# Three-layer attention recommender on one core: second layer's value products in 64x64 tiles, residual in four products, fewer waits, and placing instructions moved back

## The chip, the cores and the metric

The kernel runs on one core of a Trainium2 chip, in fp32 (its largest products in fp32r halves). The metric is the time of one execution on the device, in microseconds (us): 1217.41 us before the change, as the median of three runs (1216.84 to 1217.72).

## The reference: what is computed

```python
ids = x + OFFSETS                       # x: 2048 examples, 24 fields
e = emb_table[ids]                      # [2048, 24, 128]
att = e
for l in range(3):                      # 3 attention layers, 2 heads of 64
    Q = (att @ Wq[l]).reshape(B, F, H, dh)
    K = (att @ Wk[l]).reshape(B, F, H, dh)
    V = (att @ Wv[l]).reshape(B, F, H, dh)
    probs = softmax(einsum('bfhd,bghd->bhfg', Q, K), axis=-1)
    out = einsum('bhfg,bghd->bfhd', probs, V).reshape(B, F, E)
    att = out + att
att_out = att.reshape(B, F * E) @ final_w
h = relu(e.reshape(B, F * E) @ W1 + b1)
h = relu(h @ W2 + b2)
return sigmoid(att_out + sigmoid(h @ W3 + b3))
```

## The kernel before, in words

The kernel is written engine by engine: each engine has its own program, and semaphores tie them. The 2048 examples go in rounds of 64 (GS, NI = 32 rounds); a round has two pairs of 32 examples (PS). The activations lie transposed, with the 128 embedding values on the partitions and the examples' fields on the free axis. Wq and Wk of a layer are multiplied ahead into one matrix a head, so that the "keys" product (keys_product, L430) gives what the scores need in one go; it is done in fp32r, as high x high, low x high and high x low, six products of 384 columns a head.

A round is six steps. Step k works on layer LASTL - k % 3: the steps k = 0 and 3 on layer 2 (the last), k = 1 and 4 on layer 1 (the second), k = 2 and 5 on layer 0 (the first), each for one pair. The layers of a pair are a round apart: layer 1 in round i works on the examples of round i - 1. Rounds 0 to 2 are written out, 29 rounds run in a hardware loop (Fori(3, NI)), and two more end it.

TensorE's part of a step (step, in L468 to L494) is, in order:
- k % 3 = 1: out_product of layer 1 for the pair of three steps ago (L372), the product of values and probabilities. Then scores of the pair one step back, here layer 2's.
- k % 3 = 2: scores (layer 1's), at k = 5 the small dense product dnn_product (L422), then out_product of layer 0 (L365).
- k % 3 = 0: scores (layer 0's), then mark_products: the residual times the final weights (L402, 8 products) and the values' marks (L410, 8 products), then turn_rows (L465), which turns six blocks of newly gathered embedding rows.
- Then each step's keys for its own pair: head 0, in layers 0 and 1 the first half of the values product (L450), head 1, and the second half of the values.

scores (L386) is 32 products in tiles of 32 columns. out_product has two forms, chosen by HALVES (L61), the tuple of layers that have the first one. For layers in it (layer 0) the probabilities' block matrix holds two examples' 32x32 blocks in each half of 64 partitions, and the product is done in 64x64 tiles: 32 products of 48 columns for a pair. For layer 1 the block matrix holds four examples over all 128 partitions, and it takes 16 products of 128 x 64 weights and 96 columns. An fp32 product is two passes, and the profile counts passes: 64 and 32.

The other engines: ScalarE copies the values (L600), splits off the high part of a pair's input (L591, high_part), copies the residual and the marks out of PSUM (L643, L648), the turned rows (L607), the fields for the dense product (L614) and the keys (L624), and takes the exponentials (L636). VectorE takes the row maximum of the scores (L725), centres them (L730), adds the out product to the layer's input (add_out: L739 for a layer in HALVES, two additions of 128x384, L746 for the other, one of 128x768), normalizes and transposes the probabilities (L763 to L774), sums the marks (L781 to L790) and makes the low part (L755, low_part). SyncE moves the transposed probabilities into the block matrix in four DMAs a pair (L291). GpSimd gathers the embedding rows by indirect DMA (L322).

A product's wait can stand on the product itself, on a register instruction of TensorE's sequencer ahead of it, or on a semaphore instruction of its own. The waits of scores are keys_copied of its layer, then centred_done of the pair before (VectorE is done with scores_ps). An out product waits for its blocks' DMAs (blocks_done), its values (values_copied), and for what has to leave out_ps (att_done, e_copied, marks_copied).

At the start TensorE runs PAGE_FILL = 96 semaphore increments (L497), ahead of the first wait of its program: they only move the rest of the program to another place in its instruction memory. Then it turns x (L502), from which the gathers' indices are made, and the weights (L506, L507), and forms the joined weights (L516).

## Time and profile before

| | us |
|---|---|
| median of three runs | 1217.41 (1216.84 to 1217.72) |
| profiled execution, own time | 1214.83 |
| profiled execution, span of the trace | 1213.0 |
| TensorE matmuls busy | 1157.3 (95%) |
| VectorE busy | 895.9 (74%) |
| ScalarE busy | 891.6 (73%) |
| GpSimd busy | 393.1 (32%) |
| mean granted TensorE clock | 0.988 of full |

The span runs from the first to the last instruction in the trace; the run's own time also holds what lies around it. In rows of the timeline the first number is the start in us from the span's start, the second the time to the end of the last instruction of the group; the ends of TensorE's matmuls are modelled, so this text takes the distance from one group's start to the next one's start as what a group costs.

### The profile page before, as it was taken

The numbers are of one execution on the slowest core, as the hardware profiler recorded it, in microseconds if no ns is written. First come the engines' busy times: TensorE is split into PE (matmuls) and PEld (weight loads), VectorE is DVE, ScalarE is ACT, GpSimd is POOL, SyncE is SP. The second block draws the span as 40 slices with busy tenths as digits, with TensorE's granted clock in tenths as the row PEclk, the third lists the DMA queues.
The fourth block names the chain that finished last, engine by engine and source line by source line (L and its number), as shares of the span: only waits on it lengthen the run. The fifth ranks groups of instructions, "written<-read, shape, count | busy, mean of one in ns | idle before, by whom it ended". The sixth has DMA issues, their size and how long they took to land.

```text
span 1213.0 us, 62174 instructions
## 1 busy us (share of the span) xinstructions
PE 1157.3 (95%) x26847; PEld 1058.3 (87%) x26847; DVE 895.9 (74%) x1629; ACT 891.6 (73%) x1459; POOL 393.1 (32%) x424
## 2 busy tenths in 40 slices
PE   2689999999999999999999999999999999999985
PEld 2589989999999999999999999999999999999974
DVE  2357777788778778877877887787788778778864
ACT  2467777877877787787778778777877877787753
POOL 4624324323332432333243233334323332332000
PEclk9799999999999999999999999999999999999998
DMA  2112212211211221121122112112211211221110
GB/s 64 54 48 59 57 43 56 56 43 52 61 48 49 55 56 43 52 61 50 48 54 56 43 52 61 47 48 56 56 43 52 61 48 48 56 56 43 26 29 10
DMA packets 42685, 60.64 MB, mean 50 GB/s; under 512 B 18432, under 2 KB 20120, under 8 KB 42652
## 3 DMA queue, kind: packets, MB, share of 16 engines
q1 hardware_dynamic: 30364, 34.96, 11.3%
q0 software_dynamic: 12288, 25.19, 7.8%
q8 instruction: 27, 0.44, 0.2%
q14 instruction: 6, 0.05, 0.0%
HBM read 26.53 MB, written 0.01 MB: 22 GB/s over the span
## 4 chain that ended last, share of the span: by engine, by line
PE 93%; DVE 3%; issue 2%; DMA 1%; SPq 0%; POOL 0%; ACT 0%; DVEq 0%; POOLq 0%
PE keys_ps L430 35%; PE values_ps L450 19%; PE scores_ps L386 13%; PE out_ps L372 8%; PE out_ps L365 6%; PE out_ps L465 4%; PE values_ps L410 3%; PE values_ps L422 2%; PE out_ps L402 2%; DMA blocks<-probsT 1%; SPq L291 0%; DVE low L755 0%; POOL rows L322 0%; DVE probsT L774 0%; DVE row_max L725 0%
## 5 line engine op out<-in xcount | busy, mean ns | idle before, releaser
L322 POOL DMA_INDIRECT rows<-in_L_rec_emb_table_dram,ids_now x384 | 366.9, 955 | 650.5 <-PE out_ps L465 550.5
L624 ACT COPY keys<-keys_ps 128x768 f32<-128x768 f32 x384 | 306.9, 799 | 143.4 <-PE keys_ps L430 141.6
L450 PE MATMUL values_ps<-wv_sb,input 128*128 128x128 f32 x2048 | 277.8, 279 | 0.4 <-ACT values L600 0.4
L450 PEld LDWEIGHTS values_ps<-wv_sb,input 128*128 128x128 f32 x2048 | 262.6, 192 | 11.1 <-ACT values L600 11.1
L725 DVE TENSOR_REDUCE row_max<-scores_ps 128x16 f32<-128x384 f32 x192 | 106.5, 555 | 192.3 <-PE scores_ps L386 192.3
L430 PE MATMUL keys_ps<-high,mT_high 128*128 128x384 f32 x768 | 229.6, 380 | 13.7 <-DVE low L755 13.7
L430 PE MATMUL keys_ps<-low,mT_high 128*128 128x384 f32 x768 | 198.5, 340 | 0.3 <-issue 0.3
L430 PE MATMUL keys_ps<-high,mT_low 128*128 128x384 f32 x768 | 198.6, 340 | 0.0
L755 DVE TENSOR_TENSOR low<-input,high 128x768 fp32r<-128x768 f32 x192 | 178.4, 930 | 6.0 <-ACT high L591 6.0
L636 ACT ACTIVATE probs<-centred 128x384 f32<-128x384 f32 x192 | 101.0, 526 | 101.6 <-DVE centred L730 101.6
L386 PE MATMUL scores_ps<-keys,input 128*32 128x48 f32 x12288 | 170.8, 208 | 0.0
L600 ACT COPY values<-values_ps 128x512 f32<-128x512 f32 x256 | 149.7, 585 | 27.0 <-PE values_ps L450 15.1
L386 PEld LDWEIGHTS scores_ps<-keys,input 128*32 128x32 f32 x12288 | 144.8, 110 | 28.2 <-ACT keys L624 13.3
L591 ACT CAST high<-input 128x768 fp32r<-128x768 f32 x192 | 160.6, 837 | 0.9 <-DVE input L739 0.4
L430 PEld LDWEIGHTS keys_ps<-high,mT_high 128*128 128x128 f32 x768 | 121.6, 193 | 23.5 <-DVE low L755 15.7
L430 PEld LDWEIGHTS keys_ps<-low,mT_high 128*128 128x128 f32 x768 | 141.6, 191 | 0.0
L430 PEld LDWEIGHTS keys_ps<-high,mT_low 128*128 128x128 f32 x768 | 140.9, 191 | 0.4 <-issue 0.4
L730 DVE TENSOR_TENSOR centred<-scores_ps,row_max 128x384 f32<-128x384 f32 x192 | 107.0, 557 | 6.6
L614 ACT COPY e_fields<-input 128x384 f32<-128x384 f32 x128 | 108.9, 902 | 0.0
L372 PEld LDWEIGHTS out_ps<-blocks,values 128*64 128x64 f32 x2048 | 87.1, 137 | 19.3 <-issue 19.3
L774 DVE STREAM_TRANSPOSE probsT<-probs 128x512 f32<-128x512 f32 x128 | 91.1, 711 | 15.7
L372 PE MATMUL out_ps<-blocks,values 128*64 128x96 f32 x2048 | 99.0, 250 | 3.1 <-DMA blocks<-probsT 3.0
(91 smaller groups left out, 1068.6 us busy)
## 6 DMA issues: line engine op xcount, KB each, us to landing
blocks<-probsT SPq DMA_DIRECT2D x512, 64.0 KB
rows<-in_L_rec_emb_table_dram,ids_now POOLq DMA_INDIRECT x384, 2.5
w_sb<-in_L_rec_W_dram SPq DMA_DIRECT2D x1, 384.0 KB
x_int<-in_r_x_dram SPq DMA_DIRECT2D x1, 192.0 KB, 2.6
wq_sb<-in_L_rec_Wq_dram SPq DMA_DIRECT2D x1, 192.0 KB
wk_sb<-in_L_rec_Wk_dram SPq DMA_DIRECT2D x1, 192.0 KB
wv_sb<-in_L_rec_Wv_dram SPq DMA_DIRECT2D x1, 192.0 KB
cst<-consts_dram SPq DMA_DIRECT2D x1, 145.5 KB, 2.8
```

The costliest lines, as they stand in the source:

```text
L322: nc.gpsimd.indirect_dma_start(out=rows[:, s * GPS + k, :], out_offset=None, in_=emb_table, in_offset=bass.IndirectOffsetOnAxis(ap=ids_now ...
L372: last = nc.tensor.matmul(out_ps[h * DH:(h + 1) * DH, c, t * QB * F:(t + 1) * QB * F], values[:, lay, jt, h * DH:(h + 1) * DH], blocks[lay ...
L386: last = nc.tensor.matmul(scores_ps[q * Q:(q + 1) * Q, 0:G * F].rearrange("p (h j g) -> p h j g", h=H, j=JT)[:, :, jt, :], inputs[lay][:, ...
L430: last = nc.tensor.matmul(keys_ps[:, h, c, 0:HALF], m_part[:, lay, h, :], in_part[:, k % 2, c * HALF:(c + 1) * HALF], start=(n == 0), stop ...
L450: last = nc.tensor.matmul(values_ps[:, (jt % TV) * E:(jt % TV + 1) * E], inputs[lay][:, p, jt * QB:(jt + 1) * QB, :].rearrange("p b f -> p ...
L591: nc.scalar.copy(high[:, k % 2, :].rearrange("p (b f) -> p b f", b=PS), inputs[lay][:, p, :, 0:F]).then_inc(high_done[lay], 1)
L600: nc.scalar.copy(values[:, lay, part * TV:(part + 1) * TV, :].rearrange("p t e -> p (t e)"), values_ps[:, :]).then_inc(values_copied[lay], 1)
L614: nc.scalar.copy(e_fields[:, :, s * SB:(s + 1) * SB], inputs[0][:, s // 2, s % 2 * SB:(s % 2 + 1) * SB, 0:F].rearrange("p b f -> p f b")). ...
L624: nc.scalar.copy(keys[:, h, :, :].rearrange("p b f -> p (b f)").rearrange("p (c n) -> p c n", c=2), keys_ps[:, h, :, 0:HALF]).then_inc(key ...
L725: nc.vector.reduce_max(row_max[:], sc, axis=AX.X).then_inc(maxed[lay], 1)
L730: nc.vector.tensor_tensor(centred[:], sc, row_max[:].unsqueeze(2).to_broadcast([P, G, F]), ALU.subtract).then_inc(centred_done[lay], 1)
L755: nc.vector.tensor_tensor(low[:, k % 2, :].rearrange("p (b f) -> p b f", b=PS), inputs[lay][:, p, :, 0:F], high[:, k % 2, :].rearrange("p ...
```

## The change

It does five things.

1. **HALVES = (0, 1).** Layer 1's out product takes the form that layer 0's has: 32 products of 64x64 weights and 48 columns in place of 16 of 128x64 and 96. With it layer 1's block matrix gets half as wide, and VectorE's add_out for layer 1 becomes two additions of 128x384 in place of one of 128x768.
2. **The residual in four products.** residual_ps is out_ps[:, 0, 0:192] and no longer 96 columns in each of two banks, so L402's 8 products of 96 columns become 4 of 192. Two new semaphores (residual_done, residual_copied) take its part of marks_done and marks_copied, and its waits for att_done stand ahead of the step's scores (residual_ready).
3. **Fewer waits and increments.** keys_copied is raised once a pair and no longer once a head, e_copied and fields_done once for two groups, values_copied is split into values_half and values_copied. In the loop scores no longer waits for centred_done, nor L372's place for att_done. A small class (Body) keeps the register values that are computed for wait counts, so that each is computed once a round. Of TensorE's instructions in the loop that only count, wait or branch 21 are left of 39. The loop has 1713 instructions before (each pass is a weight load and a matmul) and 1791 after: 64 passes more for the two pairs' out products, 16 fewer for the residual, so 96 instructions more, less 18.
4. **PAGE_FILL = 186, and placed after the weights' transposes.** The 96 increments at the start go. In their place are 46 one-column products (of 4 instructions each) and 2 increments behind L507, ahead of the turning of the final weights.
5. **Round 0 in another order.** In round 0 alone ("late") a step does both heads' keys first, then waits for and does the out product, then both halves of the values.

```diff
-    HALVES = (0,)
-    PAGE_FILL = 96
+    HALVES = (0, 1)
+    PAGE_FILL = 186
...
-        residual_ps = out_ps[:, :, HALF:HALF + JT // 2 * F]
+        residual_ps = out_ps[:, 0, 0:JT * F]
...
             def out_ready(i, k):

                 lay, p = at(k)
-                pe.wait_ge(blocks_done[lay], count(i, k) * BLOCK_DMAS)
-                pe.wait_ge(values_copied[lay], count(i, k) * 2)
+                pe.wait_ge(blocks_done[lay], count(i, k, BLOCK_DMAS))
+                pe.wait_ge(values_copied[lay], count(i, k))
+
                 earlier = full_before(i, k)
-                if earlier:
+                if earlier and (isinstance(i, int) or k % L != 1):
                     pe.wait_ge(att_done[at(earlier[1])[0]], count(*earlier))
...
                     if turns(i0, k0):
-                        pe.wait_ge(e_copied, i0 * NSET + turns(i0, k0)[-1] + 1)
-                    if there(i0, k0):
-                        pe.wait_ge(marks_copied, count(i0, k0) * 2)
+                        pe.wait_ge(e_copied, times(i0, 2, k0 // L + 1))
+                    elif there(i0, k0):
+                        pe.wait_ge(residual_copied, count(i0, k0))
                 pe.sem_inc(out_free, 1)
...
             def scores(i, k):
                 lay, p = at(k)
-                pe.wait_ge(keys_copied[lay], count(i, k) * H)
+                pe.wait_ge(keys_copied[lay], count(i, k))
                 earlier = before(i, k)
-                if earlier:
+                if earlier and isinstance(i, int):
                     pe.wait_ge(centred_done[at(earlier[1])[0]], count(*earlier))
...
-            def mark_products(i, k):
-
-                lay, p = at(k)
+            def residual_ready(i, k):
+
                 i1, k1 = back(i - 1, k + 1, 0)
                 pe.wait_ge(att_done[LASTL - 1], count(i1, k1))
                 done = full_before(*back(i, k, 2))
                 pe.wait_ge(att_done[at(done[1])[0]], count(*done))
+
+            def mark_products(i, k):
+
+                lay, p = at(k)
                 by_quad = inputs[lay][:, p, :, 0:F].rearrange("p (j q) f -> p q j f", q=QB)
-                for c in range(2):
-                    for q in range(QB):
-                        last = nc.tensor.matmul(
-                            residual_ps[q * Q:(q + 1) * Q, c, :], mark_w[:, H, :],
-                            by_quad[:, q, c * (JT // 2):(c + 1) * (JT // 2), :], start=True, stop=True)
-                last.then_inc(marks_done, 1)
+                for q in range(QB):
+                    last = nc.tensor.matmul(residual_ps[q * Q:(q + 1) * Q, :], mark_w[:, H, :],
+                                            by_quad[:, q, :, :], start=True, stop=True)
+                last.then_inc(residual_done, 1)
...
-                if k % L and there(i3, k3):
+
+                late = isinstance(i, int) and i == 0
+                if k % L and there(i3, k3) and not late:
                     out_ready(i3, k3)
                 if k % L == 1 and there(i3, k3):
                     out_product(i3, k3)
+                if lay == LASTL and there(i, k):
+                    residual_ready(i, k)
                 if there(i1, k1):
                     scores(i1, k1)
...
-                if k % L == 2 and there(i3, k3):
+                if k % L == 2 and there(i3, k3) and not late:
                     out_product(i3, k3)
                 if there(i, k):
                     pe.wait_ge(low_done[lay], count(i, k))
                     keys_product(i, k, 0)
-                    if lay != LASTL:
+                    if lay != LASTL and not late:
                         values_product(i, k, 0)
                     keys_product(i, k, 1)
+                    if late and there(i3, k3):
+                        out_ready(i3, k3)
+                        out_product(i3, k3)
+                    if late:
+                        values_product(i, k, 0)
                     if lay != LASTL:
                         values_product(i, k, 1)
...
-            for _ in range(PAGE_FILL):
-                pe.sem_inc(aligned, 1)
             pe.wait_ge(cst_loaded, 16)
...
                 nc.tensor.transpose(w_ps[lay][:, P:2 * P], wk_sb[:, lay, :], ident).then_inc(w_turned, 1)
+
+
+            for _ in range(PAGE_FILL // 4):
+                nc.tensor.matmul(fw_ps[0:Q, 2 * P:2 * P + 1], ident[:, 0:Q], ident[:, 0:1], start=True, stop=True)
+            for _ in range(PAGE_FILL % 4):
+                pe.sem_inc(aligned, 1)
             nc.tensor.transpose(fw_ps[:, 0:F], fw_rows[:, :], ident[0:F, 0:F])
...
             def copy_keys(i, k, h):
                 lay, p = at(k)
-                act.wait_ge(keys_done[lay], count(i, k) * H - 1 + h)
+                act.wait_ge(keys_done[lay], count(i, k, H, h - 1))
...
-                nc.scalar.copy(keys[:, h, :, :].rearrange("p b f -> p (b f)").rearrange("p (c n) -> p c n", c=2),
-                               keys_ps[:, h, :, 0:HALF]).then_inc(keys_copied[lay], 1)
+                copied = nc.scalar.copy(
+                    keys[:, h, :, :].rearrange("p b f -> p (b f)").rearrange("p (c n) -> p c n", c=2),
+                    keys_ps[:, h, :, 0:HALF])
+                if h == H - 1:
+                    copied.then_inc(keys_copied[lay], 1)
...
-                dve.wait_ge(marks_copied, n * 2)
+                dve.wait_ge(residual_copied, n)
+                dve.wait_ge(marks_copied, n)
```

The order of TensorE's instructions, as built, at the places that matter. In the changed kernel the lines have moved: L386 is L419, L402 is L437, L372 and L365 are L395, L410 is L444, L422 is L456, L430 is L464, L450 is L484 and L465 is L499. A name in brackets is a semaphore; where several stand at one row, the last one named is waited for on the instruction itself.

The top of the loop, step k = 0, at scores and the residual. Before:

```order
L386 MATMUL scores_ps<-keys,input 32x2x24 [waits centred_done1,keys_copied0]
L386 MATMUL scores_ps<-keys,input 32x2x24 x31
L396 REGISTER_ALU
L398 REGISTER_ALU [waits att_done1]
L402 MATMUL out_ps<-input,mark_w 32x96 [waits att_done0]
L402 MATMUL out_ps<-input,mark_w 32x96 x7
L410 MATMUL values_ps<-input,mark_w 32x192 [waits values_copied0]
```

and in the changed kernel:

```order
L430 REGISTER_ALU [waits att_done1]
L419 MATMUL scores_ps<-keys,input 32x2x24 [waits keys_copied0,att_done0]
L419 MATMUL scores_ps<-keys,input 32x2x24 x31
L437 MATMUL out_ps<-input,mark_w 32x192 x4
L444 MATMUL values_ps<-input,mark_w 32x192 [waits values_copied0]
```

The waits for att_done stand ahead of scores now, the two register instructions between scores and the residual are gone, and the scores product itself waits for att_done0, with keys_copied0 on an instruction of the sequencer ahead of it.

The step k = 1, at layer 1's out product. Before:

```order
L342 REGISTER_ALU
L343 REGISTER_ALU [waits blocks_done1]
L352 ISA [waits att_done0,values_copied1]
L372 MATMUL out_ps<-blocks,values 64x96 [waits e_copied,marks_copied]
L372 MATMUL out_ps<-blocks,values 64x96 x15
L386 MATMUL scores_ps<-keys,input 32x2x24 [waits centred_done0,keys_copied2]
```

and in the changed kernel:

```order
L371 ISA
L372 REGISTER_ALU [waits blocks_done1]
L382 REGISTER_ALU [waits values_copied1]
L395 MATMUL out_ps<-blocks,values 64x48 [waits e_copied]
L395 MATMUL out_ps<-blocks,values 64x48 x31
L419 MATMUL scores_ps<-keys,input 32x2x24 [waits keys_copied2]
```

The 16 products are 32 of half the columns; the out product waits for one semaphore fewer on the way, and the scores behind it for keys_copied2 alone.

Round 0, step k = 5, from the dense product on. Before:

```order
L422 MATMUL values_ps<-e_fields,w_sb 32x64 x24
L365 MATMUL out_ps<-blocks,values 64x48 x32
L430 MATMUL keys_ps<-high,mT_high 128x384 x2
L430 MATMUL keys_ps<-low,mT_high 128x384 x2
L430 MATMUL keys_ps<-high,mT_low 128x384 x2
L450 MATMUL values_ps<-wv_sb,input 128x128 x4
L430 MATMUL keys_ps<-high,mT_high 128x384 x2
L430 MATMUL keys_ps<-low,mT_high 128x384 x2
L430 MATMUL keys_ps<-high,mT_low 128x384 x2
L450 MATMUL values_ps<-wv_sb,input 128x128 x4
L386 MATMUL scores_ps<-keys,input 32x2x24 x32
```

and in the changed kernel:

```order
L456 MATMUL values_ps<-e_fields,w_sb 32x64 x24
L464 MATMUL keys_ps<-high,mT_high 128x384 x2
L464 MATMUL keys_ps<-low,mT_high 128x384 x2
L464 MATMUL keys_ps<-high,mT_low 128x384 x2
L464 MATMUL keys_ps<-high,mT_high 128x384 x2
L464 MATMUL keys_ps<-low,mT_high 128x384 x2
L464 MATMUL keys_ps<-high,mT_low 128x384 x2
L395 MATMUL out_ps<-blocks,values 64x48 x32
L484 MATMUL values_ps<-wv_sb,input 128x128 x8
L419 MATMUL scores_ps<-keys,input 32x2x24 x32
```

The out product moved from ahead of the keys to behind them, and the values to behind the out product.

## Rows read from the trace of the kernel before

**Rows 1.** The page's chain of work that ended last, shares by line.

```profile
PE keys_ps L430 35%; PE values_ps L450 19%; PE scores_ps L386 13%; PE out_ps L372 8%; PE out_ps L365 6%; PE out_ps L465 4%; PE values_ps L410 3%; PE values_ps L422 2%; PE out_ps L402 2%; DMA blocks<-probsT 1%; SPq L291 0%; DVE low L755 0%; POOL rows L322 0%; DVE probsT L774 0%; DVE row_max L725 0%
```

**Rows 2.** Timeline of TensorE, 600 to 636 us: start, us, engine, line, shapes, passes.

```profile
603.81 0.89 PE L386 MATMUL scores_ps<-keys,input 128*32 128x48 f32 x64
604.51 0.52 PE L402 MATMUL out_ps<-input,mark_w 128*32 128x96 f32 x16
...
608.51 1.54 PE L372 MATMUL out_ps<-blocks,values 128*64 128x96 f32 x32
609.98 0.89 PE L386 MATMUL scores_ps<-keys,input 128*32 128x48 f32 x64
...
616.63 1.15 PE L365 MATMUL out_ps<-blocks,values 64*64 64x48 f32 x64
617.71 0.62 PE L430 MATMUL keys_ps<-high,mT_high 128*128 128x384 f32 x2
...
621.85 0.89 PE L386 MATMUL scores_ps<-keys,input 128*32 128x48 f32 x64
622.63 0.54 PE L402 MATMUL out_ps<-input,mark_w 128*32 128x96 f32 x16
```

**Rows 3.** Waits of TensorE's weight loads, 130 to 1140 us: us in total, times, longest.

```profile
PEld out_ps L372 <- issue: 14.2, 57, 0.2
PEld scores_ps L386 <- ACT keys L624: 10.8, 57, 0.2
```

**Rows 4.** Timeline of ScalarE, 600 to 636 us.

```profile
612.14 0.80 ACT L624 COPY keys<-keys_ps 128x768 f32<-128x768 f32 x1 [0.39 <-PE keys_ps L430]
...
613.26 0.58 ACT L600 COPY values<-values_ps 128x512 f32<-128x512 f32 x1
```

**Rows 5.** Timeline of VectorE, 600 to 636 us.

```profile
611.48 0.56 DVE L725 TENSOR_REDUCE row_max<-scores_ps 128x16 f32<-128x384 f32 x1 [1.85 <-PE scores_ps L386]
...
612.55 0.95 DVE L746 TENSOR_TENSOR input<-out_ps,input 128x768 f32<-128x768 f32 x1
...
617.84 1.02 DVE L739 TENSOR_TENSOR input<-out_ps,input 128x384 f32<-128x384 f32 x2 [0.15 <-PE out_ps L365]
```

**Rows 6.** The chain of waits at the start: start, us, what.

```profile
4.05 11.56 issue
```

**Rows 7.** Share of the DMA engines in 40 slices of 0 to 20 us.

```profile
DMA  0001897896999999300000000000000000000050
```

**Rows 8.** Timeline of TensorE, the start.

```profile
17.35 0.42 PE L507 MATMUL scores_ps<-cst,wk_sb 128*128 128x128 f32 x1
...
23.12 0.88 PE L465 MATMUL out_ps<-cst,rows 128*128 128x128 f32 x3 [0.60 <-ACT mark_w L696]
26.39 0.90 PE L465 MATMUL out_ps<-cst,rows 128*128 128x128 f32 x3 [2.39 <-DMA rows<-in_L_rec_emb_table_dram,ids_now]
```

**Rows 9.** The nearest group of short products, near the end of TensorE's timeline.

```profile
1208.51 0.93 PE L575 MATMUL keys_ps<-mark_part,cst 128*32 128x16 f32 x24
```

**Rows 10.** The chain of waits from round 0 to round 1: start, us, what.

```profile
45.00 1.51 PE values_ps L422 x48
46.50 1.89 PE out_ps L365 x64
...
53.36 0.93 PE scores_ps L386 x64
...
59.12 2.29 PE keys_ps L430 x6
```

**Rows 11.** Instruction fetches: the page's queue, whole span.

```profile
q8 instruction: 27, 0.44, 0.2%
```

**Rows 12.** All the queues of the stretch 165 to 1150 us.

```profile
q1 hardware_dynamic: 21318, 29.13, 11.5%
q0 software_dynamic: 10368, 21.25, 8.1%
```

**Rows 13.** Waits of TensorE that no engine released, 130 to 1140 us.

```profile
PE out_ps L365 <- issue: 1.1, 1, 1.1
```

More of the change, by code:

```diff
@@ L3, with __add__, __sub__, times @@
 from contextlib import ExitStack
+from dataclasses import dataclass, field
+@dataclass
+class Body:
+    number: object
+    after: int = 0
+    known: dict = field(default_factory=dict)
+    def __add__(self, n):
+        return Body(self.number, self.after + n, self.known)
+    def __sub__(self, n):
+        return self + -n
+    def times(self, a, c):
+        c += a * self.after
+        if (a, c) not in self.known:
+            self.known[a, c] = self.number * a + c
+        return self.known[a, c]
 def attention_recommender_kernel(
@@ L226, in there, with times, count @@
             return not isinstance(i, int) or 0 <= i - lay < NI
-        def count(i, k):
+        def times(i, a, c):
+            return a * i + c if isinstance(i, int) else i.times(a, c)
+        def count(i, k, each=1, more=0):
             lay, p = at(k)
-            return i * 2 + (p + 1 - 2 * lay)
+            return times(i, 2 * each, (p + 1 - 2 * lay) * each + more)
         def full_before(i, k):
@@ L415, in dnn_product @@
             def dnn_product(i):
-                pe.wait_ge(fields_done, i * NSET + NSET)
+                pe.wait_ge(fields_done, times(i, 2, 2))
                 earlier = full_before(i, NP - 1)
-                pe.wait_ge(values_copied[at(earlier[1])[0]], count(*earlier) * 2)
+                pe.wait_ge(values_copied[at(earlier[1])[0]], count(*earlier))
                 for m in range(FM):
@@ L447, in values_product @@
                     if earlier:
-                        pe.wait_ge(values_copied[at(earlier[1])[0]], count(*earlier) * 2)
+                        pe.wait_ge(values_copied[at(earlier[1])[0]], count(*earlier))
                 for jt in range(part * TV, (part + 1) * TV):
@@ L595, in copy_values @@
                 lay, p = at(k)
-                act.wait_ge(values_done[lay], count(i, k) * 2 - 1 + part)
+                act.wait_ge(values_done[lay], count(i, k, 2, part - 1))
                 i4, k4 = back(i, k, L)
@@ L639, in copy_residual @@
                 i3, k3 = back(i, k, L)
-                act.wait_ge(marks_done, count(i, k) * 2 - 1)
+                act.wait_ge(residual_done, count(i, k))
                 if there(i3, k3):
                     act.wait_ge(marked_done, count(i3, k3))
-                nc.scalar.copy(marks[:, G:GM, :].rearrange("p (c j) f -> p c (j f)", c=2),
-                               residual_ps).then_inc(marks_copied, 1)
+                nc.scalar.copy(marks[:, G:GM, :].rearrange("p j f -> p (j f)"),
+                               residual_ps).then_inc(residual_copied, 1)
             def copy_marks(i, k):
-                act.wait_ge(marks_done, count(i, k) * 2)
+                act.wait_ge(marks_done, count(i, k))
                 nc.scalar.copy(marks[:, 0:G, :].rearrange("p g f -> p (g f)"), marks_ps).then_inc(marks_copied, 1)
@@ L660, in step @@
                 if k == NP - 1 and there(i, k):
-                    act.wait_ge(dnn_done, i + 1)
-                    nc.scalar.copy(h1_part[:, bass.ds(i * GS, GS)], dnn_ps).then_inc(dnn_copied, 1)
+                    act.wait_ge(dnn_done, times(i, 1, 1))
+                    nc.scalar.copy(h1_part[:, bass.ds(times(i, GS, 0), GS)], dnn_ps).then_inc(dnn_copied, 2)
                 if turns(*back(i, k, 1)):
```

69 lines of the change are left out of this document (40 added, 29 removed).

## The prediction, made before the changed kernel had run

> **What bounds the kernel.** I read the chain of work that ended last first: TensorE's lines hold 92% of it, the keys 35, the values 19, the scores 13, layer 1's out product 8 and layer 0's 6 [rows 1]. So a microsecond of TensorE's work in the loop is a microsecond of the run, until another engine is late. Then TensorE's timeline, for what each group costs from its start to the next one's [rows 2]: layer 1's out product takes 609.98 - 608.51 = 1.47 us, layer 0's, the same arithmetic in 64x64 tiles, 617.71 - 616.63 = 1.08. Then the waits of the weight loads in 130 to 1140 us, which hold 57 pairs (28.5 rounds) and show what a wait ahead of a product costs [rows 3]; then ScalarE and VectorE at the places that the change brings nearer [rows 4, 5]; last the start, where one gap has no cause in the data: 11.56 us of issue [rows 6].
>
> **Layer 1's out product.** It becomes what layer 0's is, with 64 passes of 48 columns. Nothing suggests another price than layer 0's: 1.47 - 1.08 = 0.39 us less a pair. 57 pairs in the stretch give 22.4, the seven others 2.7: **-25.1**. At the ends TensorE also waits for others, so zero to 2.7 of the latter is sure. VectorE's addition becomes two, 1.02 us in place of 0.95 [rows 5], hidden behind TensorE's keys; uncovered it would be 57 x 0.07 = 4 us. SyncE's DMAs keep number and size.
>
> One rule speaks against this part. The rows show that a pass of 48 columns is cheap: 1.08 / 64 = 17 ns each, against 1.47 / 32 = 46 ns for one of 96 columns [rows 2]. The Trainium skill, TensorEngine Tiling (Array Packing), Performance Considerations, says that each matmul has an overhead of about 60 cycles, and not to take a tiling factor from a dimension that is already small. By it 64 passes of 25 ns would be an estimated 1.6 us and the change a loss of 0.13 a pair, some 8 us; the measured 1.08 of layer 0 decides against it, since tiles overlap there.
>
> **The residual.** 8 passes of 192 columns for 16 of 96 stream the same columns: nothing, 0.1 us either way. It starts 603.81 to 604.51 = 0.70 us after the scores in one half of the round, 621.85 to 622.63 = 0.78 in the other [rows 2]. The other half has two register instructions between them, which go. 28.5 x 0.08 = 2.2; I take **-2.0**, ends 0 and -2.2. Its wait for VectorE's addition now holds up the scores as well, but that addition ends at 617.84 + 1.02 = 618.86 [rows 5] and the scores start at 621.85 [rows 2], so the cover is 3 us.
>
> **Fewer waits.** TensorE's loop loses 18 small instructions, nearly all of which run ahead while the array is busy, so they bring nothing. One place gets worse. Layer 0's scores come straight after the values and wait for the last copy of the keys. Before, this wait stood on the product; the load began 10.8 / 57 = 0.19 us after the last one [rows 3]. Now it stands on an instruction of the sequencer ahead of it. Layer 1's out product has its waits in that form, and its load starts 14.2 / 57 = 0.25 us late [rows 3]. The difference is 0.06; ends are nothing and twice that; I take 0.07 x 57 = **+4.0** (0 to 6.8).
>
> **The start.** The 96 increments take the 11.56 us [rows 6]. Without them x is turned at about 4.05 and the gathers come up to 11.56 earlier, so the second group of rows, turned at 26.39 now after waiting for DMA [rows 8], is there at 14.8. The bound is then the weights. Their loads keep the DMA engines busy until slice 17 of 0.5 us, 8.5 us [rows 7]. The last weight is turned 17.35 - 15.61 = 1.74 after TensorE starts [rows 6, 8], so at about 10.2; from there to the first turned rows are 23.12 - 17.35 = 5.77 us. In between stand the 46 new products, 92 passes. The nearest row has 24 passes in 0.93 us, 39 ns each [rows 9]: 3.6 us, and 7.1 if the clock is at its lower level of 1.2 GHz there. So the first rows turn at 19.6 to 23.1, the second 0.9 later, 20.5 to 24.0 against 26.39. I take **-4.2**; ends -5.9 and 0 (passes into one tile that don't overlap). By the 60 cycles of the page named above, the 92 passes would be an estimated 2.3 us at 2.4 GHz.
>
> **Round 0.** From the dense product to the second pair's scores it takes 53.36 - 45.00 = 8.36 us, all of it behind the wait for the blocks [rows 10]. Afterwards the dense product and the keys run during that wait, and behind it stand the out product (1.89 [rows 10]) and the two halves of the values with ScalarE's copy between them (0.9 + 0.6 + 0.9, the copy 0.58 [rows 4]), 4.3 us. That is 4.1 less; the first pair pays the uncovered copy, 0.6; something behind may not follow. **-3.0** (0 to -4.1).
>
> **Sum:** -25.1 - 2.0 + 4.0 - 4.2 - 3.0 = -30.3 us. The profiled execution took 1214.83 with a span of 1213.0, so its successor would be 1184.5 and 1182.7. The median of the runs stands 2.6 above the profiled one: 1217.41 - 30.3 = **1187.1**.
>
> **Rivals.**
> (a) *The loop no longer fits in TensorE's instruction memory: slower.* It grows from 1713 to 1791 instructions. Each fetch moves 16 KB (0.44 MB in 27 [rows 11]), which at 64 bytes each is 256 instructions. In 165 to 1150 us no queue but the two data queues moves anything [rows 12], so a loop of 6.7 pages runs from memory. The new one is 6.996 pages: 7 if it starts on a page's edge, which the new fill is there to arrange, 8 if it is a few instructions off. If eight are too many, each of 29 rounds fetches again. The one stall of this sort in the stretch cost 1.1 us [rows 13]. Two of them a round are 64 us: 1251. From one stall of 1.0 us a round on, this eats the whole gain. The Trainium skill, Runtime: NRT & Kernel Launch, Instruction fetch mechanics, gives TensorE 128 KiB (2048 instructions, eight pages), by which 1791 fit; it also says that a taken branch out of a window of two pages forces a fetch. By that second rule both kernels would pay at each round's end, but the trace has no fetch there.
>
> (b) *Step k = 1 is bound by ScalarE and VectorE instead.* When the out product gets 0.39 shorter, everything behind it must come 0.39 sooner. ScalarE's copy of the keys at 612.14 follows an idle time of exactly 0.39 [rows 4], so this cover is used up. The values' second half waits for the copy at 613.26, which stands behind the exponential, which waits for VectorE. VectorE waited 1.85 us for those scores [rows 5], so it follows if the scores' signal comes earlier; but their last product began by 610.80, and the row maximum at 611.48. If that signal hangs on something other than the array, the gain is lost in such steps. All of them: 1187.1 + 22.4 = 1209.5. Half of them, one half of the round: 1198.
>
> (c) *The start gives nothing*, as the fill costs what the increments did: 1191.3.
>
> (d) *A pass costs the same whatever its columns.* With 46 ns for each of 64 passes a pair would be 2.94 - 1.47 = 1.47 us longer, 94 us: 1306. Layer 0's row speaks flatly against it.
>
> **Chances.** The forecast with its unknown terms 0.71; (b) 0.14, about evenly between half and whole; (c) 0.07; (a) 0.07; (d) 0.01. The forecast's own range, with the good ends of all terms (-25.1 - 2.2 + 0 - 5.9 - 4.1 = -37.3) and bad ones, is 1180 to 1199. Up to 1203 takes in (c) and half of (b). A measurement of this kernel can tell some 0.2%, 2.4 us, from no change; only (a) and (d) make it slower, and little lies in between: faster 0.90, same 0.02, slower 0.08.
>
> **What would show it.** In the changed profile: layer 1's out product at 1.08 us from start to start in the whole loop, and the distance from its scores to the values' second half as now; the load of layer 0's scores 0.06 to 0.1 later behind the values than before; the residual 0.70 behind the scores in both halves; x turned at about 4 us, the first rows at 20 to 23 and the second right behind; in round 0 the second pair's scores 4 us nearer to the landing of the first blocks; no instruction packet in the loop and some 27 in all. A round, about 1010 / 28.5 = 35.4 us now, should be 2 x 0.39 + 0.07 - 2 x 0.07 = 0.71 us shorter. I am wrong if instruction pages move in every round, if a round gets less than 0.5 us shorter, or if round 0's first keys start no earlier than now.

## The result, and the profile after

The changed kernel takes 1207.64 us (1207.08 to 1208.73) where the kernel before takes 1217.57 in the same runs: a ratio of 0.9923, 95% interval 0.9908 to 0.9938, 9.9 us. I had forecast 1187.1 with a range from 1180 to 1203. Faster was right; two thirds of the gain are missing. The profiled execution took 1207.24, 7.6 less than that of before, with a span of 1205.4.

The profile page's chain by line, to set beside [rows 1]:

```profile
PE keys_ps L464 36%; PE values_ps L484 20%; PE scores_ps L419 15%; PE out_ps L395 12%; PE out_ps L499 4%; PE values_ps L444 3%; PE values_ps L456 2%; PE out_ps L437 2%; DMA b_sb<-in_L_rec_b_dram 0%; DVE low L810 0%; PE keys_ps L551 0%; DVE centred L785 0%; DVE row_max L780 0%; DVE probsT L829 0%; DVE probs L822 0%
```

The out products fell from 14% to 12%, as meant. The scores rose from 13% to 15%, which nothing in the change asks for. TensorE's timeline of half a round:

```profile
601.99 1.15 PE L395 MATMUL out_ps<-blocks,values 64*64 64x48 f32 x64
603.06 1.09 PE L419 MATMUL scores_ps<-keys,input 128*32 128x48 f32 x64
604.09 0.63 PE L464 MATMUL keys_ps<-high,mT_high 128*128 128x384 f32 x2
...
614.11 1.05 PE L484 MATMUL values_ps<-wv_sb,input 128*128 128x128 f32 x8
615.25 0.88 PE L419 MATMUL scores_ps<-keys,input 128*32 128x48 f32 x63
```

Layer 1's out product takes 603.06 - 601.99 = 1.07 us, as layer 0's [rows 2]. But layer 2's scores behind it now take 604.09 - 603.06 = 1.03 to the next start where they took 0.82: they stop on the way. The start of the run:

```profile
3.85 0.90 PE L542 MATMUL keys_ps<-cst,x_f 128*128 128x128 f32 x3 [3.85 <-DVE x_f L867]
9.71 0.48 PE L546 MATMUL out_ps<-cst,wq_sb 128*128 128x128 f32 x1 [4.96 <-DMA b_sb<-in_L_rec_b_dram]
...
11.18 5.07 PE L551 MATMUL keys_ps<-cst 128*32 128x1 f32 x92
16.18 0.30 PE L554 MATMUL keys_ps<-cst,fw_rows 24*128 24x24 f32 x1
...
21.60 1.51 PE L499 MATMUL out_ps<-cst,rows 128*128 128x128 f32 x6 [0.61 <-ACT mark_w L750]
25.54 1.01 PE L464 MATMUL keys_ps<-high,mT_high 128*128 128x384 f32 x2 [2.42 <-DVE low L810]
...
53.28 0.92 PE L464 MATMUL keys_ps<-high,mT_high 128*128 128x384 f32 x2 [4.07 <-DVE low L810]
```

The keys that the last row of [rows 10] shows at 59.12 start at 53.28, 5.84 earlier. Start to start, averaged over the trace's 57 half rounds from 130 to 1140 us:

| place | before | after | x 57 |
|---|---|---|---|
| layer 1's out product | 1.471 | 1.078 | -22.4 |
| layer 2's scores, to the next keys | 0.821 | 1.110 | +16.5 |
| layer 0's values, second half, to its scores | 1.051 | 1.145 | +5.3 |
| layer 0's scores, residual and marks, to the rows | 1.853 | 1.795 | -3.3 |

With -5.84 ahead of the loop these make -9.7; some 2 us are given back in rounds 1 and 2 and at the end, where single waits fall differently. The four rows make 3.9 us, so a round of the loop got 3.9 / 28.5 = 0.14 us shorter, where the prediction had named less than 0.5 as a sign of being wrong. The first and third row lie within the ranges forecast for them, the fourth 1.1 us beyond its good end. The second stood in no term: it is the missing gain.

### The profile page after: what moved, and what is told of

Its sections match the earlier page's. It is cut to its first block, busy times and chain, and to the rows that moved or that the text cites. A ratio compares the mean times of both kernels' runs of the same rounds, so it can differ in the third digit from the quotient of the medians.

```text
span 1205.4 us, 64885 instructions
## 1 busy us (share of the span) xinstructions
PE 1155.0 (96%) x28475; PEld 1058.2 (88%) x28475; DVE 901.3 (75%) x1693; ACT 888.5 (74%) x1459; POOL 389.9 (32%) x424
## 4 chain that ended last, share of the span: by engine, by line
PE 95%; DVE 2%; issue 1%; ACT 1%; DMA 0%; SPq 0%; ACTq 0%
PE keys_ps L464 36%; PE values_ps L484 20%; PE scores_ps L419 15%; PE out_ps L395 12%; PE out_ps L499 4%; PE values_ps L444 3%; PE values_ps L456 2%; PE out_ps L437 2%; DMA b_sb<-in_L_rec_b_dram 0%; DVE low L810 0%; PE keys_ps L551 0%; DVE centred L785 0%; DVE row_max L780 0%; DVE probsT L829 0%; DVE probs L822 0%
## 5 line engine op out<-in xcount | busy, mean ns | idle before, releaser
L484 PE MATMUL values_ps<-wv_sb,input 128*128 128x128 f32 x2048 | 277.7, 279 | 1.5 <-ACT values L647 1.4
L484 PEld LDWEIGHTS values_ps<-wv_sb,input 128*128 128x128 f32 x2048 | 262.1, 192 | 12.6 <-ACT values L647 12.5
L464 PE MATMUL keys_ps<-high,mT_high 128*128 128x384 f32 x768 | 230.7, 382 | 13.4 <-DVE low L810 13.4
L464 PE MATMUL keys_ps<-high,mT_low 128*128 128x384 f32 x768 | 200.0, 342 | 0.0
L464 PE MATMUL keys_ps<-low,mT_high 128*128 128x384 f32 x768 | 199.6, 342 | 0.0
L419 PE MATMUL scores_ps<-keys,input 128*32 128x48 f32 x12288 | 187.0, 208 | 6.6 <-ACT keys L675 0.6
L419 PEld LDWEIGHTS scores_ps<-keys,input 128*32 128x32 f32 x12288 | 158.0, 109 | 33.8 <-issue 18.9
L395 PEld LDWEIGHTS out_ps<-blocks,values 64*64 64x64 f32 x8192 | 132.8, 136 | 27.4 <-issue 22.5
L395 PE MATMUL out_ps<-blocks,values 64*64 64x48 f32 x8192 | 149.0, 221 | 5.6 <-issue 3.3
L464 PEld LDWEIGHTS keys_ps<-high,mT_high 128*128 128x128 f32 x768 | 122.4, 194 | 23.5 <-DVE low L810 15.6
L464 PEld LDWEIGHTS keys_ps<-low,mT_high 128*128 128x128 f32 x768 | 142.6, 192 | 0.0
L464 PEld LDWEIGHTS keys_ps<-high,mT_low 128*128 128x128 f32 x768 | 142.2, 192 | 0.0
L794 DVE TENSOR_TENSOR input<-out_ps,input 128x384 f32<-128x384 f32 x256 | 129.8, 548 | 14.7 <-PE out_ps L395 14.7
```

Of the source, the lines that this page charges most:

```text
L395: last = nc.tensor.matmul(out_ps[h * DH:(h + 1) * DH, c, jt * 2 * F:(jt + 1) * 2 * F], values[r, lay, jt, h * DH:(h + 1) * DH], blocks[lay ...
L419: last = nc.tensor.matmul(scores_ps[q * Q:(q + 1) * Q, 0:G * F].rearrange("p (h j g) -> p h j g", h=H, j=JT)[:, :, jt, :], inputs[lay][:, ...
L464: last = nc.tensor.matmul(keys_ps[:, h, c, 0:HALF], m_part[:, lay, h, :], in_part[:, k % 2, c * HALF:(c + 1) * HALF], start=(n == 0), stop ...
L484: last = nc.tensor.matmul(values_ps[:, (jt % TV) * E:(jt % TV + 1) * E], inputs[lay][:, p, jt * QB:(jt + 1) * QB, :].rearrange("p b f -> p ...
L794: last = nc.vector.tensor_tensor(inputs[lay + 1][:, p, :, 0:F].rearrange("p (j c b) f -> p c j b f", c=2, b=2)[:, c], out_ps[:, c, 0:HALF] ...
```

## The experiments

Every comparison is with the kernel before on the same chip; its median was 1217.2 to 1218.5 in all sets. I looked first at what ran beside the stop: GpSimd's gathers did. In 1114 us and later, where the gathers are over, the scores of the changed kernel take 0.818 again, and once inside the loop too (621 us), where GpSimd made a pause of 1.28 us. One of the slow groups, and the fast one at 621 us:

```profile
602.95 0.94 POOL L351 DMA_INDIRECT rows<-in_L_rec_emb_table_dram,ids_now  x1 [0.30 <-issue]
603.06 1.09 PE L419 MATMUL scores_ps<-keys,input 128*32 128x48 f32 x64
...
621.02 0.89 PE L419 MATMUL scores_ps<-keys,input 128*32 128x48 f32 x64
621.90 0.95 POOL L351 DMA_INDIRECT rows<-in_L_rec_emb_table_dram,ids_now  x1 [1.28 <-issue]
```

In the kernel before, the gather at this place starts 609.98 - 609.47 = 0.51 us ahead of layer 2's scores [rows 2], in the changed one 0.11:

```profile
609.47 0.98 POOL L322 DMA_INDIRECT rows<-in_L_rec_emb_table_dram,ids_now  x1 [0.30 <-issue]
```

**1. The gathers later** (e1, e2). In gather_group, with the first wait for e1, the second for e2:

```diff
+                        if s % 2 == 0:
+                            pool.wait_ge(keys_done[0], (i - 1) * 4 + s + 1)
+                            pool.sem_inc(rows_free, 1)
...
+                            pool.wait_ge(fields_done, (i - 1) * 2 + s // 2 + 1)
```

> The changed kernel, with GpSimd's six gathers of a half round held back until the first keys of step k = 2 (or 5) are done. Nothing else differs. Theory A (TensorE gets its instructions more slowly while GpSimd prepares a gather, and 64 passes of the out product plus 64 of the scores drain what it has queued): the stop in the middle of layer 2's scores goes, they take 0.82 us again from start to next start instead of 1.11 on average; 57 x 0.29 = 16.5 us less than the changed kernel's 1207.6: about 1191. Theory B (128 short passes in a row outrun the sequencer whatever else runs): no change, 1207 to 1208, scores at 1.11. Rival of both: the later gathers come too late for the turning of the rows: a wait for DMA ahead of L499 and a slower kernel, over 1210.

> The same, but the gathers are held back only until the fields are copied (fields_done), about 2 us behind layer 2's scores, so that they run beside layer 1's scores, the dense product and layer 0's out product. Theory A: layer 2's scores are back at 0.82 us, but a stop now appears in one of those groups (at most 0.2 to 0.4 us a half round), so a time between 1191 and 1208. Theory B: no change, 1207 to 1208, scores of layer 2 at 1.11. If what counts is only that the sequencer was held by a wait shortly before the out product, no stop appears elsewhere and it equals the first run, 1191.

e2: 1192.86, ratio 0.9800 (0.9771 to 0.9829). Layer 2's scores are at 0.818 in every round, and no other group is slower by more than 0.02. The whole loss goes when the gathers are elsewhere: the first of the six started 2.6 us before layer 2's scores and now starts 2.95 us after them. e1: 1209.41, ratio 0.9942 (0.9924 to 0.9961), no gain: layer 2's scores are at 0.823, but layer 0's scores, residual and marks, which now have the gathers beside them, take 2.09 to the rows instead of 1.795, and 57 x 0.30 us eat the gain. So B is refuted, and of theory A it is shown that the gathers must be beside the scores; that TensorE's queue is drained by the short passes ahead is not shown (see 6 and 7). My expectation of e1 took the new place for harmless, and that of e2, a new stop beside the gathers, missed too. TensorE and GpSimd in e2:

```profile
564.62 0.94 POOL L354 DMA_INDIRECT rows<-in_L_rec_emb_table_dram,ids_now  x1 [8.66 <-ACT e_fields L666]
...
565.87 1.28 POOL L354 DMA_INDIRECT rows<-in_L_rec_emb_table_dram,ids_now  x1 [0.30 <-issue]
566.69 0.89 PE L422 MATMUL scores_ps<-keys,input 128*32 128x48 f32 x64
...
567.45 1.71 POOL L354 DMA_INDIRECT rows<-in_L_rec_emb_table_dram,ids_now  x1 [0.30 <-issue]
567.53 0.88 PE L459 MATMUL values_ps<-e_fields,w_sb 128*32 128x64 f32 x48
...
568.34 1.15 PE L398 MATMUL out_ps<-blocks,values 64*64 64x48 f32 x64
```

Scores, dense product and out product run at their old pace, and it is the gathers that get longer: 1.28 and 1.71 us for 0.94.

**2. The 64x64 form undone** (e3): `HALVES = (0,)` in the changed kernel.

> The changed kernel with HALVES = (0,): layer 1's out product again as 16 products of 128x64, all other parts of the change kept. What the 64x64 form brought is read from the difference. Both theories: the out product 0.39 longer, layer 2's scores back at 0.82 without a stop, so 57 x (0.39 - 0.29) = 6 us slower than the changed kernel, about 1213 to 1214. My prediction as it stood, with no stop, would have said 25 us slower, 1232.

1211.84, ratio 0.9960 (0.9947 to 0.9973): 4.2 slower than the changed kernel, near the 6 expected and far from 25. The out product is back at 1.471 and layer 2's scores at 0.818 in the median. The first gather starts 3.0 us ahead of those scores, as in the kernel before; in the changed kernel it is 2.6.

**3. The keys' wait back on the product** (e4):

```diff
                 pe.wait_ge(att_done[at(done[1])[0]], count(*done))
+                pe.sem_inc(aligned, 1)
```

> The changed kernel with one semaphore increment behind the two waits of residual_ready, which takes the wait for att_done0 off the scores product, so that keys_copied0 is waited for on the product itself again. Theory (the wait on an instruction of the sequencer costs 0.09 us at each of layer 0's scores): values' second half to scores 1.05 us again instead of 1.14, 57 x 0.09 = 5 us less than 1207.6: about 1202.5. Rival (the 0.09 come from the wait for VectorE's addition or from the sequencer being busy): no change, or the stop in layer 2's scores changes with it.

1204.24, ratio 0.9904 (0.9879 to 0.9929), 3.4 us less than the changed kernel, where 5 were expected. Values to scores is 1.051 again, but the scores themselves take 0.704 to the residual where they took 0.677, 1.5 us over the 57; the weight loads' waits name ScalarE instead of issue, as in [rows 3]:

```profile
PEld scores_ps L419 <- ACT keys L676: 10.7, 57, 0.2
```

**4. Is it SyncE?** (e5) Beside the stop SyncE also issues layer 0's block DMAs. They are held back behind the scores:

```diff
                 sp.wait_ge(probs_turned[lay], count(i1, k1))
                 sp.sem_inc(blocks_free, 1)
+                if lay == 0 and there(i, k):
+                    sp.wait_ge(scores_done[LASTL], count(i, k))
+                    sp.sem_inc(blocks_free, 1)
```

> The changed kernel with SyncE's four DMAs of layer 0's blocks held back until layer 2's scores are done; the gathers stay where they are, beside those scores. The first two runs showed a stop in layer 2's scores with gathers and these DMA issues beside them, one in the residual's and marks' group when the gathers ran beside layer 1's DMA issues, and none when the gathers ran beside neither. Theory C (it takes both, GpSimd's gathers and SyncE's issues, to hold up TensorE's instructions): scores back at 0.82 from 1.11 us, 57 x 0.29 = 16 us less than 1207.6, about 1191. Theory A (gathers alone do it): the stop stays, 1207 to 1208.

1228.11, ratio 1.0079 (1.0052 to 1.0107). Layer 2's scores are at 0.973, with the gathers at the same distance from them: without SyncE's block DMAs half of the stop is left, so theory C fell, and the issues or their data lengthen it. The run is slower for another reason, which shows in TensorE's waits: the blocks now come too late for layer 1's scores, in front of which they are waited for.

```profile
PE scores_ps L422 <- DMA blocks<-probsT: 25.7, 55, 1.6
```

**5. Both repairs, and the gathers' place in the kernel before** (e6, e7): e2 and e4 together, and e2's wait in the kernel before, in that kernel's count of fields_done.

> The changed kernel with both repairs: gathers from fields_done on, and keys_copied0 waited for on the scores product. The two were worth 14.8 and 3.4 us by themselves and touch different steps, so they should add: 1207.6 - 18 = about 1189.5. If the keys repair moves layer 0's scores into something else, it stays at 1192.9.

> The kernel before with its gathers held back until the fields are copied, as in e2. All theories: its scores of layer 2 follow a product of 46 ns a pass and stop nowhere (0.82 us but for one round), so nothing is to be won: 1217 to 1218, within 1 us of the kernel before. If it got faster by 10 us or more, the repair would be a gain of its own and not one that the 64x64 product needs.

e6: 1185.84, ratio 0.9741 (0.9721 to 0.9761), 21.8 under the changed kernel, 3.6 more than the two by themselves; I don't know why. e7: 1222.14, ratio 1.0038 (1.0023 to 1.0053), slower, not the same. There layer 1's scores stop beside the gathers that did nothing in e2: 0.98 for 0.818 in the half of the round where the out product follows, and 0.876 for 0.838 in the other, where the dense product behind them takes 0.857 for 0.808. The stop thus needs neither the 64x64 product nor short passes ahead: here long passes of the values go before.

**6. Why there and not in e2?** (e9, e12, e13, e15) e12 is e3 with e2's wait. e13 is e12 with `if earlier:` for `if earlier and isinstance(i, int):` in scores, which brings the waits for centred_done back. e9 and e15 put a memset with its semaphore on GpSimd ahead of each six gathers, in the changed kernel (128x520) and in e12 (128x200):

```diff
+                            nc.gpsimd.memset(idle_tile[:], 0.0).then_inc(idled, 1)
+                            pool.wait_ge(idled, (i - 1) * 2 + s // 2 + 1)
+                            pool.sem_inc(rows_free, 1)
```

> The changed kernel with a memset of 128x520 (0.5 us, some 0.6 to 0.7 with its semaphore) on GpSimd ahead of each group of six gathers; its gathers run at the same stage, only that much later. In the changed profile the gap in layer 2's scores stood about 0.5 us behind the start of a gather: gather at 602.95, gap at 603.47. If that is the rule, the gap now falls behind the scores, into the keys, whose long passes leave time: scores at 0.82 to 0.9 us in most steps, 1192 to 1198. If instead any gather beside the scores slows them, they stay at 1.1 and the time at 1207 to 1208.

> The third run's kernel (HALVES = (0,), all else of the change kept) with its gathers from fields_done on. In the kernel before the same gathers slowed layer 1's scores (0.985 for 0.818) and the run by 0.4%; in the changed kernel they slowed nothing. If the waits in front of the products decide (the change's loop has fewer), scores of layer 1 stay at 0.82 here and the time equals the third run's, 1211 to 1212. If the 64x64 form decides, they are at 0.985 as in the kernel before, about 1216.

> The same with the waits for centred_done back in the loop's scores (six instructions of the sequencer a round). If these waits decide whether a gather beside layer 1's scores slows them, the scores go to about 0.985 as in the kernel before, and the time is 57 x 0.1 = 4 to 6 us above the run before it. If not, it is within 2 us of it.

> The kernel of e12 with a memset of 128x200 on GpSimd ahead of each six gathers, which puts them 0.3 to 0.4 us later. In e12 the gap in layer 1's scores (one of 0.10 to 0.12 us, scores 0.98 in place of 0.82) stood 0.5 us behind a gather's start in both halves of the round (gathers at 561.21 and 578.63, gaps at 561.70 and 579.14, scores from 561.11 and 578.57 on, 0.7 us long). If the place of the gathers' half-microsecond points in the scores decides, they now fall behind the scores: these are back at 0.82 us, and the time is about 57 x 0.16 = 9 us less than e12's 1219, near 1210. If any gather beside the scores slows them, they stay at 0.98 and the time within 2 us of 1219.

e12: 1219.36, ratio 1.0005 (0.9992 to 1.0017), layer 1's scores at 0.97 (0.88 ahead of the dense product), as in e7. e13: 1224.77, ratio 1.0058 (1.0041 to 1.0075), scores the same. The waits don't decide; the 5.4 us that e13 takes more stand elsewhere, between layer 0's values and its scores (1.248 for 1.144). e15: 1215.74, ratio 0.9987 (0.9973 to 1.0001), scores at 0.817 and 0.838 in every round, although gathers run beside them still. Its first gather starts 2.98 us behind layer 2's scores, e12's 2.58, and e2's, where nothing stopped either, 2.95. Of the 9 us expected for it 3.6 came: the expectation took the larger stop for both halves of the round, and the keys groups got up to 0.02 longer each, I don't know why. e9: 1220.13, ratio 1.0027 (1.0008 to 1.0045), against its expectation: scores at 1.28, with one or two gaps each. So the moment at which a gather meets the scores matters. The table by stretches of 0.2 us (from and to, us, TensorE busy, in brackets the passes of which some part falls into the stretch, granted clock, DMA share, GB/s), first of e12 (the scores start at 561.11, a gather at 561.21):

```profile
561.20:561.40 0.20, 0.20 (x27) 1.00 0.00 0
561.40:561.60 0.20, 0.20 (x37) 1.00 0.00 0
561.60:561.80 0.20, 0.20 (x28) 1.00 0.97 246
561.80:562.00 0.20, 0.20 (x20) 1.00 0.26 82
```

then in the changed kernel:

```profile
603.00:603.20 0.20, 0.20 (x23) 1.00 0.00 0
603.20:603.40 0.20, 0.20 (x31) 1.00 0.45 102
603.40:603.60 0.20, 0.20 (x25) 1.00 0.83 215
603.60:603.80 0.20, 0.20 (x23) 1.00 0.68 246
603.80:604.00 0.20, 0.20 (x29) 1.00 0.27 92
```

and in e2, where only block data move beside layer 2's scores:

```profile
561.80:562.00 0.20, 0.20 (x29) 1.00 0.00 0
562.00:562.20 0.20, 0.20 (x38) 1.00 0.92 215
562.20:562.40 0.20, 0.20 (x36) 1.00 0.48 113
```

Undisturbed scores show 36 to 38 passes in a stretch (e12 at 561.4, e2 at 562.0). In e12 they fall to 28 just as data move, half a microsecond behind a gather's start. In e2 the same DMA share, of blocks, leaves them at 38. The gathers' own data do no more, where no gather begins beside them: in the changed kernel the sixth gather runs from 606.69 to 607.64, and its data move while layer 1's scores run, from 608.29 on (the last row: the queues of 608.3 to 609.0, where nothing else moves):

```profile
608.20:608.40 0.20, 0.20 (x11) 1.00 0.38 102
608.40:608.60 0.20, 0.20 (x28) 1.00 0.85 225
608.60:608.80 0.20, 0.20 (x39) 1.00 0.03 0
...
q0 software_dynamic: 32, 0.07, 36.0%
```

These scores take 0.84 to the dense product, as without data; so it is with 56 of the 58 groups of layer 1's scores from 130 to 1140 us, which have some 30 gather packets each beside them; none takes more than 0.84. The data alone are therefore not what stops the passes. From 130 to 1140 us the gaps in the scores (over 0.09 us from the start of one pass to the next) lie at a median of 0.51 us behind the last gather's start in the changed kernel (54 gaps), 0.54 in e5 (54), 0.49 in e7, e12 and e13 (158 together); in e2, e6 and e15 there is none. In e9 (89 gaps) it is 0.91: there the gather itself takes 1.28 to 1.36 us. The half microsecond is not the whole rule: in e9 the sixth gather also starts 0.2 to 0.4 us ahead of layer 1's scores in 27 half rounds, so that its point lies inside them, and they take 0.82.

**7. Are the short products ahead needed?** (e14) In step k % 3 = 1 head 0's keys go between out product and scores. This kernel leaves out one product of the dense part in the loop, so that it keeps its seven pages, and its dense result is incomplete:

```diff
+                between = k % L == 1 and not isinstance(i, int)
+                if between:
+                    pe.wait_ge(keys_copied[LASTL], count(i1, k1))
+                    pe.wait_ge(low_done[lay], count(i, k))
+                    keys_product(i, k, 0)
                 if there(i1, k1):
-                    scores(i1, k1)
+                    scores(i1, k1, between)
...
```

> The changed kernel, gathers unmoved, with head 0's keys of the step put between layer 1's out product and layer 2's scores (one product of the dense part in layer 0 is left out in the loop, so that the loop still has its seven pages; the dense result is therefore incomplete). Theory (128 short passes in a row leave TensorE without queued instructions, and only then a gather beside them shows): six long passes in between let the queue fill, the scores are at 0.82 to 0.9 us, and the time falls by up to 16 us to 1191 to 1196, unless VectorE, which gets the scores 1.2 us later, becomes the bound. If any short passes beside gathers and block DMAs are slowed, the scores stay at 1.0 or more and the time at 1205 or above.

1253.51, ratio 1.0291 (1.0274 to 1.0308), against both expectations. The scores to the values take 0.945, between two different neighbours, so this can't be set against 0.82 exactly, and the gathers meet them at other moments; e7 answers the question instead. What this run shows is the price of later scores. The values' second half waits for ScalarE:

```profile
PE values_ps L487 <- ACT values L656: 26.0, 55, 1.1
```

VectorE and ScalarE have little time to give in this step, as my rival (b) had it; the change did not reach them.

**8. Round 0 in the old order** (e8): `late = False`.

> The changed kernel with round 0 in the old order (out product ahead of the keys, values between them). My prediction gave the new order 3.0 us. In the changed profile the dense product of round 0 starts at 38.19 and the second pair's scores 9.32 us later, against 8.36 before; what it gains is that it starts before the blocks have landed. Expect 1.7 us slower than the changed kernel, 1209.3 (0 to 3).

1210.43, ratio 0.9939 (0.9919 to 0.9959): the new order is worth 2.8 us by the medians, 2.4 by the spans. Round 1's first keys start at 54.65 there, 1.37 later than in the changed kernel; the rest comes behind the loop.

**9. The fill** (e10, e11): `PAGE_FILL = 58`; and e6 with the 46 products moved ahead of `pe.wait_ge(loaded, N_LOADED)`.

> The changed kernel with PAGE_FILL = 58: 14 products and 2 increments, 128 instructions fewer, half a page, so that the loop of 1791 instructions spreads over eight pages of 256 and not seven. The fill's 92 passes took 5.0 us, 28 take 1.5: the start is 3.5 us shorter. If eight pages fit, that is all: 1204. If they don't (my rival a), pages are fetched in each of 29 rounds, the instruction queue shows some 58 to 230 packets more, and at 1.1 us a stall the time is 1235 to 1260.

> The two repairs (gathers from fields_done on, keys_copied0 on the product) and the 46 fill products moved to between the x transposes and the wait for the weights, where TensorE stands idle from 4.75 to 9.71 us in the changed profile. The fill's 5.0 us go from the path: the first turned rows at about 16.6 in place of 21.6. 1185.8 - 5 = about 1181, 3.0% under the kernel before.

e10: 1466.98, ratio 1.2044 (1.2008 to 1.2079). With the loop over eight pages, a stretch of 1100 us (about 24.6 rounds, of 44.65 us each) holds

```profile
q8 instruction: 221, 3.62, 1.5%
```

instruction packets, nine a round, where the changed kernel has none, and TensorE's waits are for no engine's work:

```profile
PE scores_ps L419 <- issue: 122.8, 50, 3.1
PE out_ps L395 <- issue: 30.3, 26, 1.6
```

The mean granted clock fell to 0.921. So rival (a) is real, and the length of the fill holds it off. The Trainium skill, Runtime: NRT & Kernel Launch, Instruction fetch mechanics, puts TensorE's instruction memory at 2048 instructions and says that it is a FIFO in blocks of 256. The trace agrees with the block and with the whole loop being fetched anew once it is too long; but eight blocks did not stay. Its rule that a taken branch out of a window of two pages forces a fetch is not what TensorE shows: at seven pages it branches back in every round, and between 165 and 1140 us the changed kernel's trace has no instruction packet.

e11: 1182.39, ratio 0.9713 (0.9693 to 0.9732), the fastest, 25 us under the changed kernel. The fill hides in the wait for the weights, whose turning starts at 10.10 for 9.71:

```profile
4.66 5.07 PE L549 MATMUL keys_ps<-cst 128*32 128x1 f32 x92
10.10 0.47 PE L554 MATMUL out_ps<-cst,wq_sb 128*128 128x128 f32 x1 [0.37 <-DMA b_sb<-in_L_rec_b_dram]
...
16.99 1.51 PE L503 MATMUL out_ps<-cst,rows 128*128 128x128 f32 x6 [0.61 <-ACT mark_w L754]
```

## Why the prediction missed

- **Layer 1's out product**, -25.1 with 22.4 in the loop: the product itself gave exactly the 22.4. What failed is the step that took its neighbours as they were. I priced each group by its own row and asked only whether a wait on ScalarE or VectorE would take the gain; I did not ask what runs beside the scores once they start 0.39 earlier. Before, the gather nearest ahead of them started 0.5 us before them, now 0.1, so that the moment half a microsecond into it falls among their passes: +16.5 us. e2 shows it by moving only the gathers. The trace of before had the hint: one round at 628 us in which GpSimd had paused for 1.28 us and these scores took 1.01 instead of 0.82.
- **Rival (b)**, 1209.5, named nearly the measured time and the right step, but by a mechanism that did not act: the values' second half waits for ScalarE 10.1 us in 58 times, as before. The number is no merit of it.
- **Waits**, +4.0: measured +5.3 in the trace and 3.4 by e4, since 1.5 us come back between the scores and the residual. Right, from one row of weight loads.
- **Residual**, -2.0: the three groups gave -3.3, of which the 1.5 us just named come with the new form of the wait.
- **The start**, -4.2: the first keys start at 25.54 for 29.71, -4.17. The parts were less exact: 92 passes took 5.0 us (54 ns each, not 39), and both groups of rows turn together. By the 60 cycles of the Trainium skill's TensorEngine Tiling (Array Packing), Performance Considerations, it would be an estimated 2.3 us at 2.4 GHz: the measured time is twice that. The granted clock of the stretch is 1.00, yet the products around the fill also ran at about half their later pace: six turned rows take 1.51 us at 21.60 and 0.88 at 33.17.
- **Round 0**, -3.0: 2.4 to 2.8 by e8's times, but up to round 1's first keys the trace has 5.84 - 4.17 = 1.67 less than before. The dense product waits for its fields now, 4.15 us, not for the blocks.
- **Rival (a)**, 1251 if it came: it did not come, and e10 shows that it would have cost 260 us, not 64. The price was under by a factor of four, since I took two stalls of 1.1 us a round where nine pages come.
- **The range**: its bad end, 1199, keeps the 2.7 us outside the stretch that the prediction itself calls unsure; without them it would be 1202, which the measured time lies above as well.

Open is what in a gather stops the short passes. Its data alone don't (see 6); what GpSimd does half a microsecond into a gather was not changed by itself in any run, nor is it clear why the sixth gather spares the scores in e9, or who gives way when (the scores in e12, the gather in e2).

## What to carry to other kernels

When a group of short matmuls moves in time, look at what other engines and queues do beside its new place, not only at who waits for whom: here moving the gathers by 5.6 us was worth 14.8 us, one and a half times the whole change. Whether a loop stays in instruction memory is a cliff and not a slope: here seven pages cost nothing and eight cost 260 us, so count a loop's instructions, and where it starts, before adding any. Alignment fill costs next to nothing if it stands in a wait that is there anyway.

## What was unexpected of the hardware

- The 64 passes of the scores, begun within 0.7 us, mostly stop for 0.10 to 0.27 us when the moment 0.5 us after the start of an indirect DMA on GpSimd falls among them, and 0.82 us become 0.94 to 1.25; in other places the gather gets longer, from 0.94 to 1.71 us, and TensorE doesn't stop. Neither block DMAs nor a gather's own data at the same DMA share did anything by themselves.
- A TensorE loop of 1791 instructions in seven pages fetches nothing; over eight pages it fetches nine a round, and a round takes 9.4 us more.
